# LoRA-A and gate second among the transfers, W in quarters, first norms on VectorE, and new stage-one lists for all engines

## The edit

LoRA-A and gate (pieces 0 and 1, one transfer, named `lora`) are loaded right after tile 0 and split in two halves. Tile 1 is third. W comes in four quarters of one contraction block each (pieces 2 to 5) where it came in two halves, and its matmuls for tiles 0 and 1 are listed one by one (`Whh0` to `Whh3`). Tile 2 moves behind W, the bias and LoRA-B. Staging places are now fixed by piece, so that only pieces 7, 11 and 12 wait for one to come free. The norms of tiles 0 to 2 move from ScalarE to VectorE. There are 13 dummy pairs where there were 12, six of them ahead of `T1:0` and the others between the first products. The lists of all engines are new; of these the parts up to about tile 2 are shown.

```diff
@@ -52,11 +52,20 @@
 
 HALF = KT * D // 2
-PIECE_END = [KT * AG, KT * AG + HALF, O_B, O_K] + [O_K + (i + 1) * HALF for i in range((RES - O_K) // HALF)]
+
+
+PIECE_END = [HALF // D * AG, KT * AG] + [KT * AG + (kt + 1) * D for kt in range(KT)] + [O_K]
+PIECE_END += [O_K + (i + 1) * HALF for i in range((RES - O_K) // HALF)]
 PIECE = [(a, b) for a, b in zip([0] + PIECE_END, PIECE_END)]
-STAGING = 4
-
-DVE_PIECES = (0, 1, 6, 8, 9)
+W_PIECE, B_PIECE = 2, 2 + KT
+K_PIECE, V_PIECE, Q_PIECE = (B_PIECE + 1 + 2 * i for i in range(3))
+
+
+STAGE_AT = [("raw0", 0), ("raw0", PIECE_END[0])] + [("skip", kt * D) for kt in range(KT)] + [("raw1", 0)]
+STAGE_AT += [("raw0", 0), ("raw1", D), ("body", 0), ("body", HALF), ("raw0", 0), ("raw1", D)]
+STAGE_AFTER = {K_PIECE: 1, Q_PIECE: K_PIECE, Q_PIECE + 1: K_PIECE + 1}
+
+DVE_PIECES = (0, 1, 3, 5, 7, 11, 12)
 
@@ -70,42 +79,44 @@
 
 LOW_WEIGHTS_LAST = {"W": (0, 1), "K": (0,), "V": (0,), "Q": (PRE,)}
 PE_STAGE1 = (
-    "warm:0 warm:1 warm:2 warm:3 warm:4 T1:0 warm:5 warm:6 T1:1 warm:7 warm:8 warm:9 warm:10 warm:11 AGh:0 AGl:0 "
-    "Whha:0 AGh:1 T1:2 AGl:1 Whhb:0 Wlha:0 Wlhb:0 Whla:0 TG:0 Whh:1 Wlh:1 Whlb:0 WBh:0 WBl:0 TG:1 Whl:1 WBh:1 "
-    "WBl:1 Bhh:2 Ahh:2 Ahl:2 T1:3 T2:0 Blh:2 Alh:2 Bhl:2 Ahh:3 Khha:0 Khhb:0 Klhb:0 Klha:0 Ahl:3 Bhh:3 Khla:0 "
-    "Alh:3 TG:2 Khlb:0 T1:4 Vhha:0 WBh:2 Vlha:0 WBl:2 Bhl:3 Blh:3 Vhhb:0 Vlhb:0 Vhla:0 Bhh:4 T2:1 Ahh:4 Ahl:4 "
...
+    "warm:0 warm:1 warm:2 warm:3 warm:7 warm:6 T1:0 warm:4 warm:8 warm:5 AGh:0 AGl:0 Whh0:0 Wlh0:0 warm:11 warm:12 T1:1 Wlh1:0 "
+    "Whl0:0 Whh1:0 warm:10 warm:9 Whl1:0 Wlh2:0 Whh3:0 Whh0:1 Wlh1:1 AGh:1 AGl:1 TG:0 Whl0:1 Whl1:1 Whl2:0 Whl3:0 "
+    "Whh2:0 Wlh3:0 Wlh0:1 WBh:0 WBl:0 T1:2 Wlh3:1 Wlh2:1 Whh1:1 Whl2:1 Whh3:1 TG:1 Whl3:1 Whh2:1 Bhh:2 Ahh:2 "
+    "WBh:1 Bhl:2 Ahl:2 T1:3 WBl:1 Alh:2 T2:0 Blh:2 Bhh:3 Ahh:3 Ahl:3 Khha:0 Vhha:0 Klha:0 Khla:0 TG:2 Khhb:0 "
...
 DVE_STAGE1 = (
-    "st1:0 st1:1 st1:2 T1lo:0 T1lo:1 lo:0 lo:1 choice:0 gating:0 choice:1 TGlo:0 gating:1 st1:3 TGlo:1 x1:0 st2:0 "
-    "T1lo:2 x1:1 st2:1 T2lo:0 st1:4 choice:2 T1lo:3 gating:2 lo:6 TGlo:2 st1:5 x1:2 choice:3 T1lo:4 st2:2 "
-    "gating:3 T2lo:1 wv:0 choice:4 st1:6 T2lo:2 TGlo:3 lo:8 x1:3 gating:4 st2:3 tr:5 wv:1 TGlo:4 x1:4 T1lo:5 "
...
+    "st1:0 norm1:0 lo:0 lo:1 T1lo:0 st1:1 norm1:1 choice:0 lo:3 T1lo:1 gating:0 lo:5 st1:2 TGlo:0 norm1:2 "
+    "choice:1 gating:1 x1:0 st1:3 TGlo:1 st2:0 T1lo:2 lo:7 x1:1 choice:2 st2:1 T2lo:0 T1lo:3 gating:2 st1:4 "
+    "TGlo:2 st1:5 choice:3 x1:2 gating:3 T1lo:4 lo:11 st2:2 T2lo:1 wv:0 choice:4 TGlo:3 T2lo:2 lo:12 gating:4 "
...
 ACT_STAGE1 = (
-    "norm1:0 T1hi:0 norm1:1 T1hi:1 hi:0 hi:1 norm1:2 hi:2 ex:0 hi:3 TGhi:0 ex:1 TGhi:1 T1hi:2 hi:4 norm1:3 "
-    "norm2:0 T1hi:3 hi:5 T2hi:0 ex:2 hi:6 hi:7 norm1:4 TGhi:2 ksq:0 norm2:1 norm1:5 T1hi:4 ex:3 kexp:0 T2hi:1 "
...
+    "hi:0 hi:1 T1hi:0 hi:2 hi:3 ex:0 T1hi:1 hi:4 hi:5 hi:6 TGhi:0 ex:1 T1hi:2 hi:7 TGhi:1 norm1:3 norm2:0 hi:8 "
+    "T1hi:3 hi:9 T2hi:0 hi:10 ex:2 hi:11 TGhi:2 norm2:1 hi:12 norm1:4 ex:3 ksq:0 T1hi:4 norm1:5 kexp:0 T2hi:1 "
...
 POOL_STAGE1 = (
-    "rstd1:0 rstd1:1 rstd1:2 lo:2 bias:0 lo:3 resid1:0 resid1:1 rstd1:3 resid1:2 lo:4 resid1:3 lo:5 rstd2:0 "
-    "rstd1:4 kscale:0 lo:7 rstd2:1 resid1:4 accw:0 rstd1:5 kscale:1 accv:0 rstd2:2 accw:1 accv:1 kscale:2 rstd1:6 "
...
+    "rstd1:0 lo:2 rstd1:1 lo:4 lo:6 bias:0 resid1:0 resid1:1 rstd1:2 resid1:2 lo:8 lo:9 rstd1:3 lo:10 rstd2:0 "
+    "kscale:0 rstd1:4 accw:0 resid1:3 rstd2:1 kscale:1 accv:0 accw:1 resid1:4 rstd2:2 kscale:2 rstd1:5 accv:1 "
...
 SP_STAGE1 = (
-    "x:0 x:1 x:2 piece:0 piece:1 piece:2 gbias:0 piece:3 const:0 bias:0 x:3 piece:4 piece:5 piece:6 x:4 piece:7 "
-    "x:5 piece:9 x:6 xs:5 piece:8 xq:5 xs:6 x:7 xq:6 rec:0 xs:7 rec:1 xq:7")
+    "x:0 lora:0 x:1 gbias:0 piece:2 const:0 piece:3 piece:4 piece:5 bias:0 piece:6 x:2 x:3 piece:7 piece:9 "
+    "piece:8 piece:10 x:4 piece:11 x:5 piece:12 x:6 xs:5 xq:5 x:7 rec:1 xs:6 xq:6 rec:0 xs:7 xq:7")
 
 LATE_F = NF - PLACES
@@ -314,25 +325,25 @@
         ):
             S[name] = sem(name)
         x_loaded = [sem(f"x{i}_loaded") for i in range(len(x0))]
-        staged = [sem(f"staged{i}") for i in range(STAGING)]
+        staged = [sem(f"staged{i}") for i in range(len(PIECE))]
         raw_loaded = [sem(f"raw{i}_loaded") for i in range(2)]
         out_stored = sem("out_stored")
-        staging = [raw[0], raw[1], skip_all, body_all]
+        staging = {"raw0": raw[0], "raw1": raw[1], "skip": skip_all, "body": body_all}
 
         def piece_in(part, i):
 
-            if i > 2:
+            if i >= B_PIECE:
                 a, b = PIECE[i]
                 return res[:, part, a:b]
             blocks = res[:, part, 0:O_B].rearrange("p (k c) -> p k c", k=KT)
-            return blocks[:, :, 0:AG] if i == 0 else blocks[:, (i - 1) * KT // 2:i * KT // 2, AG:AGW]
+            if i >= W_PIECE:
+                return blocks[:, i - W_PIECE, AG:AGW]
+            return blocks[:, i * KT // 2:(i + 1) * KT // 2, 0:AG]
 
         def staged_piece(i):
-            a, b = PIECE[i]
-            rows = staging[i % STAGING][:, 0:b - a]
-            if i > 2:
-                return rows
-            return rows.rearrange("p (k c) -> p k c", k=KT if i == 0 else KT // 2)
+            (a, b), (name, at) = PIECE[i], STAGE_AT[i]
+            rows = staging[name][:, at:at + b - a]
+            return rows if i >= W_PIECE else rows.rearrange("p (k c) -> p k c", k=KT // 2)
 
         def apart(eng):
 
@@ -420,11 +431,13 @@
             sp.dma_start(x0[n % len(x0)][:, :], x[n * P:(n + 1) * P, :]).then_inc(x_loaded[n % len(x0)], 16)
 
         def sp_piece(sp, i):
-            if i >= STAGING:
-                sp.wait_ge(S["res_hi_ready"], i - STAGING + 1)
-                piece_lo_wait(sp, i - STAGING)
-            a, b = PIECE[i]
-            sp.dma_start(staging[i % STAGING][:, 0:b - a], resident[:, a:b]).then_inc(staged[i % STAGING], 16)
+            if i in STAGE_AFTER:
+                sp.wait_ge(S["res_hi_ready"], STAGE_AFTER[i] + 1)
+                for earlier in range(STAGE_AFTER[i] + 1):
+                    if i == K_PIECE or earlier == STAGE_AFTER[i]:
+                        piece_lo_wait(sp, earlier)
+            (a, b), (name, at) = PIECE[i], STAGE_AT[i]
+            sp.dma_start(staging[name][:, at:at + b - a], resident[:, a:b]).then_inc(staged[i], 16)
 
         def sp_record(sp, f):
             if f < 2:
@@ -461,6 +474,8 @@
                 sp_store_rows(sp, n)
             elif name == "xq":
                 sp_load_blocks(sp, n)
+            elif name == "lora":
+                sp.dma_start(raw[0][:, 0:KT * AG], resident[:, 0:KT * AG]).then_inc(staged[1], 16)
             elif name == "piece":
                 sp_piece(sp, n)
             elif name == "rec":
@@ -521,6 +536,9 @@
             b, hi = ag_bank(k, n), xt(k, n)[0]
             pe.wait_ge(S[f"xt_hi{SET[k]}"], n + 1)
             for kt in range(KT):
+                if n == 0 and kt % 2 == 0:
+                    pe.wait_ge(S["res_hi_ready"], kt // 2 + 1)
+                    piece_lo_wait(pe, kt // 2)
                 w, cols = ag_cols(kt)
                 pe.matmul(b[:, 0:2 * AG].rearrange("p (h a) -> p h a", h=2), hi[:, cols], res[:, :, w],
                           start=kt == 0, stop=False)
@@ -571,6 +589,12 @@
                 if m > 0:
                     pe.wait_ge(S["eq_ready"], m)
 
+        def pe_weight_wait(pe, kind, piece):
+            if kind == "hl":
+                piece_lo_wait(pe, piece)
+            else:
+                pe.wait_ge(S["res_hi_ready"], piece + 1)
+
         def pe_stage1(pe, name, n):
             m = n - PRE
             if name == "warm":
@@ -583,9 +607,6 @@
                     pe.wait_ge(S["ident_ready"], 2)
                 pe_transpose_norm(pe, 1, n)
             elif name == "AGh":
-                if n == 0:
-                    pe.wait_ge(S["res_hi_ready"], 1)
-                    piece_lo_wait(pe, 0)
                 pe_lora_a_hi(pe, 1, n)
             elif name == "AGl":
                 pe_lora_a_lo(pe, 1, n)
@@ -604,15 +625,14 @@
                     last.then_inc(S["ag_done1"], 1)
             elif name[0] in "WKVQ" and name[1:3] in KIND:
                 matrix, kind, half = name[0], name[1:3], name[3:]
-                kts = {"": range(KT), "a": range(KT // 2), "b": range(KT // 2, KT)}[half]
+                kts = {"": range(KT), "a": range(KT // 2), "b": range(KT // 2, KT),
+                       **{str(kt): range(kt, kt + 1) for kt in range(KT)}}[half]
                 if kind == "hh" and half in ("", "a"):
                     pe_bank_free(pe, matrix, n)
-                if n == 0 or n == PRE and matrix == "Q":
-                    piece = {"W": 1, "K": 4, "V": 6, "Q": 8}[matrix] + (half == "b")
-                    if kind == "hh":
-                        pe.wait_ge(S["res_hi_ready"], piece + 1)
-                    elif kind == "hl":
-                        piece_lo_wait(pe, piece)
+                if matrix == "W" and half:
```

(18 more changed lines are left out.)

## The computation

```python
def ffn(h):                                   # W 512x512, E = 8 experts, R = 16
    base = h @ W.T + b
    logits = h @ gate_w.T + gate_b            # 8 per row
    gates = softmax(top_k(logits, 2))
    xA = einsum('nd,erd->ner', h, lora_A)     # 8 x 16 = 128 per row
    return base + sum over the 2 chosen experts of gate * (xA @ lora_B)

def attn(h):
    q, k, v = split(rms(h) @ w_qkv.T)
    w = exp(rms(k))
    y = sigmoid(rms(q)) * cumsum(w * v) / (cumsum(w) + 1e-06)
    u, g = split(y @ w_swiglu.T)              # 2048 each
    return h + u * silu(g) @ w_out.T

x = x + 0.5 * ffn(layernorm(x))
x = x + attn(layernorm(x))
x = x + 0.5 * ffn(layernorm(x))
```

## The kernel as it stood

| | before |
|---|---|
| median of 3 runs | 272.13 us (271.46 to 297.87) |
| the profiled execution | 271.75 us |
| span of its slowest core, core 2 | 270.0 us (all cores 268.7 to 270.0) |
| TensorE busy | 265.1 us, 98% |
| TensorE weight loads | 225.8 us, 84% |
| VectorE busy | 169.8 us, 63% |
| ScalarE busy | 110.5 us, 41% |
| GpSimd busy | 87.2 us, 32% |
| chain that ended last | PE 94%, DMA 4%, SPq 1% |
| moved by the transfers | 22.56 MB |

### Its profile

How to read it: one execution, slowest core, us unless ns; L and a number is a source line. 1 busy time by engine, 2 the same in 40 slices (tenths; PEclk the granted TensorE clock), 3 DMA queues, 4 the chain that set the end, 5 groups by cost and what they waited for, 6 DMA issues and landing times.

```text
span 270.0 us, 4128 instructions; the slowest of 8 cores (268.7 to 270.0 us)
## 1 busy us (share of the span) xinstructions
PE 265.1 (98%) x1381; PEld 225.8 (84%) x1381; DVE 169.8 (63%) x407; ACT 110.5 (41%) x207; POOL 87.2 (32%) x161
## 2 busy tenths in 40 slices
PE   8999999999999999999999999999999999999996
PEld 8879998888888988899888888888888888888885
DVE  3577788572789788978733554434544553278973
ACT  3636846433366565476523243232442441112110
POOL 5299998878553664600000000000000000028300
PEclk9999999999999999999999999999999999999999
DMA  6976264206500301203333321333312300000013
GB/s 164 265 237 157 78 168 107 41 2 170 142 2 0 117 0 16 105 2 117 118 119 117 117 63 57 115 117 117 101 39 97 117 0 4 0 0 2 0 39 117
DMA packets 12836, 22.56 MB, mean 84 GB/s; under 512 B 7312, under 2 KB 7568, under 8 KB 12816
## 3 DMA queue, kind: packets, MB, share of 16 engines
q1 hardware_dynamic: 12816, 22.31, 27.3%
HBM read 20.47 MB, written 1.84 MB: 83 GB/s over the span
## 4 chain that ended last, share of the span: by engine, by line
PE 94%; DMA 4%; SPq 1%; ACT 0%; DVE 0%; issue 0%
PE bank_pair L501 16%; PE bank_u L501 8%; PE side_b L501 8%; PE bank_pair L710 4%; PE bank_pair L713 4%; PE bank_pair L711 4%; DMA skip<-resident 4%; PE bank_g L481 3%; PE bank_pair L481 3%; PE bank_u L481 3%; PE side_b L483 3%; PE side_b L481 3%; PE bank_pair L483 3%; PE bank_u L483 3%; PE bank_pair L482 3%; PE bank_g L483 3%
## 5 line engine op out<-in xcount | busy, mean ns | idle before, releaser
L1355 POOL TENSOR_TENSOR skip<-skip,half_bias 128x512 f32<-128x512 f32 x4 | 5.1, 1292 | 126.8 <-DVE body_tok L987 126.8
L501 PE MATMUL bank_pair<-res,xt_hi 128*128 128x512 f32 (+2 forms) x160 | 35.0, 351 | 0.5 <-ACT res L812 0.5
L501 PEld LDWEIGHTS bank_pair<-res,xt_hi 128*128 128x128 f32 x160 | 26.2, 188 | 3.6 <-ACT res L812 0.7
L964 DVE TENSOR_TENSOR res<-raw,res 128x512 fp32r<-128x512 f32 (+2 forms) x34 | 24.0, 734 | 2.3 <-ACT res L812 2.3
L812 ACT ACTIVATE res<-raw 128x512 fp32r<-128x512 f32 (+2 forms) x36 | 23.4, 682 | 0.5 <-DMA raw<-resident 0.5
L1198 DVE SCALAR_TENSOR_TENSOR hid<-hid,bank_pair 128x512 f32<-128x512 f32 x8 | 5.5, 688 | 22.7 <-ACT hid L942 22.6
L501 PE MATMUL bank_pair<-res,xt_lo 128*128 128x512 f32 (+2 forms) x80 | 18.0, 349 | 0.0
L501 PE MATMUL side_b<-res,xt_hi 128*128 128x512 f32 x64 | 18.0, 401 | 0.0
L812 ACT ACTIVATE h_hi<-hid 128x512 fp32r<-128x512 f32 x12 | 7.6, 632 | 24.2 <-DVE hid L1204 24.2
L501 PE MATMUL bank_u<-res,xt_hi 128*128 128x512 f32 x64 | 17.1, 401 | 0.0
L1198 DVE SCALAR_TENSOR_TENSOR hid<-hid,bank_g 128x512 f32<-128x512 f32 x8 | 5.5, 688 | 18.1 <-ACT hid L942 18.0
(11 more groups left out here) (333 smaller groups left out, 737.2 us busy)
## 6 DMA issues: line engine op xcount, KB each, us to landing
raw<-stream SPq DMA_DIRECT2D x16, 768.0 KB, 4.9
raw<-resident SPq DMA_DIRECT2D x5, 512.0 KB, 5.7
x<-x_rows SPq DMA_DIRECT2D x8, 256.0 KB, 3.5
skip<-resident SPq DMA_DIRECT2D x2, 512.0 KB, 6.9
turned_rows<-norm SPq DMA_DIRECT2D x3, 256.0 KB, 3.3
in_blocks<-turned_rows SPq DMA_DIRECT2D x12, 64.0 KB, 3.2
out_rows<-skip SPq DMA_DIRECT2D x3, 256.0 KB, 2.0
body_tok<-resident SPq DMA_DIRECT2D x1, 512.0 KB, 5.2
```

The costliest lines, as they stand in the source:

```text
L501: last = pe.matmul(acc, part[:, kt * P:(kt + 1) * P], res[:, weight, o + kt * step:o + kt * step + width], start=kind == "hh" and kt == 0, ...
L964: dve.tensor_tensor(lo, src, f32(hi), ALU.subtract).then_inc(S[ready], 1)
```

## Forecast, written ahead of the run

TensorE, busy for 98% of the span, was taken to bound the kernel, with only some 10 us lost before 13.9 us winnable. Cutting that loss to about 8 us wins 2 us, giving 270.2 us, range 268.5 to 272.2.

## Measured

Change in run time: +0.48%.

The changed kernel takes 272.90 us (median of 17 runs, 271.52 to 273.56) against 271.54 us before; the ratio is 1.0048, with an interval of 1.0036 to 1.0061. It is slower by some 1.3 us, where 2 us faster was forecast and 272.2 was the upper end of the range. Some executions, of the kernel before above all, took 298 to 306 us with the cores of a die at a lower granted clock; the ratios and core spans here leave them out.

The account below looks back on a forecast made before the run.

Parts of the forecast that it names:

- The sign: Whole kernel: 2 us won; chances 0.03 faster by over 2%, 0.95 within 2%, 0.02 slower.
- the sum: Head up to 13.9 us: TensorE's loss falls from some 10 us to about 8, so 2 us are won.
- nothing gets less work: Behind 13.9 us: no less work, only small waits added or removed, since TensorE had none of size there.
- strongest way to the other side: Around tiles 1 and 2: VectorE's single line and GpSimd's quarter splits starve TensorE beyond the head's win; 273.5 us.
- Some 10 us are lost before 13.9, and only that can be won: Head: TensorE does about 3.9 us of real work in 13.9; the rest is dummies and gaps.
- Tiles 1 and 2 no longer lie ahead, LoRA-A at about 5, W's quarters at 7 to 11.4: Head transfers: tiles 1 and 2 (256 KB each) leave LoRA-A's way, tile 2 W's; LoRA-A about 5 us, quarters 7 to 11.4.
- The first product starts near 7.2: Tile 0: statistics until 4.7 us, norm about 0.72, transposes, high part 0.60, then the first product near 7.2.
- The transfers feed TensorE until 11.5, by when it has done 4.4 us; the loss is 8 us: Head: each quarter gives tile 0 three matmuls (0.7 us); with small gaps at 12 to 16 the loss is about 8.
- the 2 us: Whole kernel: the win forecast from cutting TensorE's loss of some 10 us to about 8.
- Tile 1 pays, its transposes move from 7.6 to about 9.5: Tile 1: statistics behind tile 0's low part; transposes from 7.6 to about 9.5 us, products to about 11, in time to fill.

Follow-up runs that it names:

- race decided: Changed kernel plus one wait: GpSimd starts LoRA-B's low part (piece 6) only after VectorE's low part of W's last quarter (piece 5); 271.49 us, ratio 1.0001.

## Review

### Why the prediction was wrong

**The sign: a race that was not in the sum.** The prediction held that behind 13.9 us nothing gets less work and the new lists can add or remove only small waits. That step failed: the main cause of the measured 1.3 us is one collision of VectorE and GpSimd at 13.5 us, which adds its waits from 14 to 21. VectorE's low part of W's last quarter and GpSimd's low part of LoRA-B came up within 0.05 us of each other on three of eight cores in the trace. On the two of them where GpSimd was first, VectorE's took 1.80 us instead of 0.69, TensorE's weight loads then waited 2.5 us for VectorE up to 24 us (0.8 on a core where VectorE was first), and the same matmuls some 107 us into the kernel started about 1.1 us later than on the other cores. Late spans (over 270.2 us) were 34 of 136, and as the slowest of eight cores sets the time, they slowed 15 of 17 runs. With one wait that always lets VectorE go first the kernel took 271.49 us, that of the kernel before (ratio 1.0001, 0.9991 to 1.0011); with one that always lets GpSimd go first 273.04 us (1.0057). The prediction's strongest way to the other side had the place (VectorE with norms, splits and gate chain in one line, beside GpSimd's splits of the quarters) and at 273.5 us a price near the measured 272.90. That nearness is luck in part: it told of starving on every core and of no collision, it lay outside the stated range, and the sum took each engine's operations at the duration that they have alone. That two engines slow each other, and that a quarter of the cores being late is enough to set the time of eight, was nowhere in it.

**"Some 10 us are lost before 13.9, and only that can be won": held as far as tried.** No kernel tried won more than 0.8 us on the median core. An estimate from the starts of the matmuls, each real one counted at its usual spacing (0.23 us for 512 columns), agrees: of the first 13.9 us TensorE was without real work for 9.7 before the change (median of the cores), and for 8.9 in the kernel that won the 0.8 (race decided, four dummy pairs ahead, none between the products, splits of W first, norms on ScalarE).

**"Tiles 1 and 2 no longer lie ahead, LoRA-A at about 5, W's quarters at 7 to 11.4": nearly.** On one core LoRA-A had landed at 5.6 us, the first quarter at 7.8, the last at about 10.9 (issued at about 4.5, 6.4 to landing). The transfers delivered what was expected.

**"The first product starts near 7.2": the mechanism held, the size was off.** It started at 8.03 us in the median of the cores (7.23 on the best), against 10.33 before. The sum had left out that six dummy pairs, one more than before, stand ahead of tile 0's transposes: their matmuls start 0.21 us apart until some time between 4.4 and 7.4 us, by core, and 0.11 apart only behind that, so that the transposes began at 6.33 us (before 5.68) although the norm was ready at 4.9 to 5.8. With four pairs ahead (and the race decided) they began at 5.35, the first product started at 7.67, and the median core was 0.3 us shorter.

**"The transfers feed TensorE until 11.5, by when it has done 4.4 us; the loss is 8 us": this step failed.** This is the step behind the 2 us that were not won. A landed quarter is not a usable one. On core 1, one of the late two, W's last quarter had landed at about 10.9 but its high part was written at 12.7, as ScalarE first waited 1.5 us for tile 0's gate chain. The low part of the second quarter was written at 11.9, as VectorE stood in tile 1's norm (1.55 us, beside a split on GpSimd) and in the choice of experts. TensorE spent two stretches of 0.89 us on dummies meanwhile and had done about 3.4 us of real work at 12.7 (two groups of transposes at 0.44, 0.9 for LoRA-A, seven matmuls of 0.23): a loss of 9.3 already, where 8 was forecast for the whole head. All of this lies ahead of the collision. By the same estimate as above, the loss in the first 13.9 us was 9.6 us in the median of the cores, and 9.9 with the race decided, against 9.7 before: the head had won nothing.

**Where the 2 us went on cores that the race leaves alone.** No single place. Measured on the kernel with the race decided (median core span 269.1 us, before 269.3), each of three edits alone gave 0.1 to 0.3 us on the median core and nothing that the ratio shows: norms back on ScalarE 268.9, no dummies between the products 269.0, four dummy pairs ahead 268.8. Three splits of W ahead of tile 0's gate chain, on top of no dummies between, gave 269.1 (before beside it 269.45), with the norms back too 268.85. All of them together gave 268.5, ratio 0.9986 (0.9977 to 0.9995). A reading that fits all the runs is that from 7 to 20 us several chains of almost equal length run side by side (transfers with ScalarE's high parts, VectorE's line, the dummies), and whichever is shortened, the next is waited for. It is argued from the waits that took each other's place (with the dummies gone, 1.6 us for high parts of W), and not shown: the share of each was not isolated, and which chain is last once all are shortened was not tried.

**"Tile 1 pays, its transposes move from 7.6 to about 9.5": off by 0.9.** They started at 10.42 in the median of the cores. The late start of the whole head and the dummies ahead of them both hold them: with the dummies between the products gone they started at 10.03 (10.64 with the race decided alone), and with fewer dummies ahead, the norms on ScalarE and the splits of W first as well at 9.37.

### What to carry to other kernels

Look at all cores, not the mean of one: when a program that is the same on eight cores has spans in two clusters, compare one core of each line by line; an operation that takes twice as long on the late ones is the suspect, and a wait that fixes its order tests it. When work is moved to VectorE or handed out anew, check which GpSimd operations now run beside it, and fix the order of two that come within a tenth of a microsecond of each other by a wait; here one wait was worth 1.3 us. A transfer brought forward is worth only what the engines behind it can take up, so carry the sum on to the instruction that writes the operand, and count dummies ahead of the first real work as work.

### What the runs showed of the hardware

- Two splits of 128x512, one on VectorE and one on GpSimd, both from SBUF to SBUF, hardly overlap: VectorE's took 1.80 us behind GpSimd's and 0.69 ahead of it, GpSimd's 1.82 when it started 0.01 us behind VectorE's, and 1.30 ahead of it. A norm on VectorE (one input) took 1.55 and 1.15 us beside GpSimd's work and 0.48 to 0.49 alone, while VectorE's statistics took 0.68 us either way (at 15.24 us on core 1, beside GpSimd's scaling of the bias).
- The first matmuls of 128 columns, dummies and transposes alike, start 0.21 us apart, later ones 0.11. The profile's windows show a granted clock of 1.00 for both, but its records of the granted clock only begin at 4.37 to 7.40 us, by core, and where the change falls into a row of dummies it lies within 0.06 us behind the first record (4.42 behind 4.37 on core 1, 5.89 behind 5.83 on core 3). So the 1.00 ahead of that is no measured level; the doubled spacing is what 1.2 in place of 2.4 GHz would give. The transposes behind the same 24 dummies began at 5.53 us on one core and at 6.59 on another.
- With the dummies between the first products gone, four pairs ahead, the norms on ScalarE and the splits of W first, TensorE stood idle for 1.15 us on one core of eight, and behind that its granted clock was 0.50 (1.2 GHz) from 11.7 to 15.1 us; matmuls of 512 columns started 0.43 us apart there and 0.23 at 1.00. That core's span was 270.2 us, the others' 268.1 to 268.8. A mean granted clock of 0.994 over a core's span was seen in 3 of 336 core executions of kernels without the dummies between the products, and in none of 424 of kernels with them.
